# Filling an attention operand stack from DRAM by twelve gathers with repeated reads, in place of twenty plain ones

## The chip, the cores and the metric

The kernel runs on one core of a Trainium2 chip, as one launch. The metric is the device time in microseconds (us). The kernel before took 1272.2 us, the median of three runs (1271.71 to 1273.64).

## The reference

Sixteen independent batches of 256 tokens with 256 features pass through four layers: a low-rank adapter made from a condition vector, a graph attention with 20 neighbours, a transformer block with 16 heads of 16 channels, and a linear attention. The change touches only the scores of the transformer block's attention:

```python
q = (xm @ Wq + bq).reshape(B, S, NH, DH)      # NH = 16 heads, DH = 16 channels, S = 256 tokens
k = (xm @ Wk + bk).reshape(B, S, NH, DH)
q = q / DH
w = jnp.einsum('bqhc,bkhc->bhqk', q, k)
w = jax.nn.softmax(w, axis=-1)
```

## The kernel before, in words

Weights are loaded once and stay on chip. The batches go through in 16 slots (8 pairs of 2). A slot handles three batches at different depths: the attention and the MLP of one batch (steps marked A), the linear attention of the batch before it (L), and the first layers of the next batch (F, G). On every engine the order of the steps is written out by hand, in the tables `BEGIN`, `ORDER` and `END`, and each engine works strictly in that order, so that a step which waits holds up all that stands behind it on its engine.

The score product is done in bfloat16 at nearly float32 accuracy. Q and K are each split into three bfloat16 parts (`part`, the first the largest). Six products of parts are added up by one matmul with a contraction of 6 x 16 = 96 rows. For that, six blocks of 16 rows (one per product) must lie under one another in `stack[:, 0]` for Q and in `stack[:, 1]` for K. Block j holds part `SPLIT_Q[j]` of Q and part `SPLIT_K[j]` of K. A further two rows hold ones and the negated row maximum, for the second pass that feeds the exponential.

`fill_stack`, a step of the SyncE queue (SP), moves the parts there through DRAM. It stores each part to the DRAM tensor `scr` (L475, six DMAs of 128 KB a slot) as ACT or DVE finishes it. Then it gathers rows of 4 KB each (8 heads x 256 tokens in bfloat16) from `scr` into `stack` (L478). The heads go in two halves, i = 0 and i = 1; a half has 6 x 16 rows for Q and as many for K, thus 192 rows of 4 KB or 786 KB. A half's completion is counted on the semaphore `stacked[i]`.

On TensorE (PE) the step m0 takes the first half's rows, m0 to m3 work on heads 0 to 7 and m4 to m7 on heads 8 to 15. The steps m0 and m4 wait for the two halves:

```python
if u % 4 == 0:
    pe.wait_ge(*count(stacked[u // 4], it, s, 16 * N_STACK))
```

DVE takes the row maxima of each step (L1368). The maxima go back by SP as rows of `stack` (L502, one DMA has 8 rows of 512 B), and the same stack serves the steps e0 to e7, whose results ACT puts through the exponential (L1063). Between the steps A of PE stand matmuls on an identity (`VB<-ident`), whose results nobody reads.

Of the kernel before, what the change touches and what calls it, by code (L numbers as in the profile page):

```python
# [12 lines left out]
B, T, D = 16, 256, 256  # L13
# [4 lines left out]
DH = D // H  # L18
# [8 lines left out]
NEG = -9000000000000000.0  # L27
SLOTS = 2
PAIRS = B // SLOTS
SPLIT_Q = (0, 0, 1, 1, 0, 2)  # L30
SPLIT_K = (0, 1, 0, 1, 2, 0)
KS = DH * len(SPLIT_Q)
KM = KS + 2
HALF = H // 2
N_STACK = 6 + 4

# [160 lines left out]
def build(nc, x_in, cond_in, adj_in, w_in, v_in, r_in, s_in, low_in, out):  # L199
    ctx = ExitStack()  # L200
    with ctx:
# [121 lines left out]
        scr = nc.dram_tensor("scr", [2, 3, C * P, T], BF16, kind="Internal").ap()  # L323
# [38 lines left out]
        def count(sm, it, s, n, back=0):  # L362

            return sm, it * (SLOTS * n) + (s + 1 - back) * n
# [37 lines left out]
        def begun(it, s):  # L402

            return isinstance(it, int) and it == 0 and s == 0

        def each(name, stage, n):
            return {f"{name}{i}": (lambda it, s, i=i: stage(it, s, i)) for i in range(n)}
# [26 lines left out]
        @block.sync  # L434
        def _(sp):
            sp.dma_start(ct[:, :], cond_in).then_inc(ld_cond, 16)
            sp.dma_start(V[:, :], v_in).then_inc(ld_vec, 16)
            sp.dma_start(start_w, s_in[:, 0:2 * C * D]).then_inc(ld_start, 16)
            for p in range(4):
                sp.dma_start(low_w[p], low_in[p]).then_inc(ld_low[p], 16)  # L440
            sp.dma_start(x[:, :, :], x_in[0:1].rearrange("o p c t -> p (o c) t")).then_inc(ld_x, 16)
            sp.dma_start(W[:, 0:second], w_in[:, 0:second]).then_inc(ld_w[0], 16)
            sp.dma_start(R[:, :], r_in.to_broadcast([P, R_TOTAL])).then_inc(ld_row, 16)
            sp.wait_ge(*const.at("ones"))
            sp.dma_start(ones_d.rearrange("a (p n) -> (a p) n", n=2 * H * T // P), ones_b[:, :]).then_inc(ones_out, 16)
            sp.wait_ge(*pre_pe.at("low0"))
            sp.dma_start(adj, adj_in[0:1].rearrange("o (t p) n -> p (o t) n", p=P)).then_inc(ld_adj, 16)
            sp.dma_start(mod_w, s_in[:, 2 * C * D:].rearrange("p (c n) -> p c n", c=C)).then_inc(ld_mod, 16)
            sp.wait_ge(ones_out, 16)
            sp.wait_ge(*pre_pe.at("low1"))  # L450
            sp.dma_start(stack[KS:KM, 1, :, :].rearrange("p h t -> p (h t)"), ones_d).then_inc(ones_in, 16)
            sp.wait_ge(*pre_pe.at("low3"))
            sp.dma_start(W[:, second:], w_in[:, second:]).then_inc(ld_w[1], 16)

            def load_x(it, s):
                if begun(it, s):
                    return
                sp.wait_ge(*dve_low.prev(s, it, "x1"))
                sp.dma_start(x[:, :, :], x_in[bass.ds(it * SLOTS + s, 1)].rearrange("o p c t -> p (o c) t"))\
                    .then_inc(ld_x, 16)  # L460

            def load_adj(it, s):
                if begun(it, s):
                    return
                sp.wait_ge(*dve_adj.prev(s, it, "adjw"))
                sp.dma_start(adj, adj_in[bass.ds(it * SLOTS + s, 1)].rearrange("o (t p) n -> p (o t) n", p=P))\
                    .then_inc(ld_adj, 16)

            def fill_stack(it, s):
                for j, (ready, out_sem) in enumerate(((act_qk.at(s, it, "c1k"), first_out),  # L470
                                                      (act_att.at(s, it, "c2k"), first_out),
                                                      (dve_att.at(s, it, "ck"), third_out))):
                    sp.wait_ge(*ready)
                    for k in range(2):
                        sp.dma_start(scr[k, j].rearrange("(c p) t -> p c t", p=P), part[:, j, k]).then_inc(out_sem, 16)  # L475

                def gather(i, k, j, n, src):
                    sp.dma_start(stack[j * DH:(j + n) * DH, k, i * HALF:(i + 1) * HALF, :].rearrange("p h t -> p (h t)"),  # L478
                                 src).then_inc(stacked[i], 16)

                def rows_of(i, k, lo, hi):
                    src = scr[k, lo:hi].rearrange("j (c h) t -> (j c) h t", c=DH)
                    return src[:, i * HALF:(i + 1) * HALF, :].rearrange("p h t -> p (h t)")

                sp.wait_ge(*pe_att.prev(s, it, "e7"))
                sp.wait_ge(*count(first_out, it, s, 64))
                for i in range(2):
                    for j in range(4):
                        gather(i, 0, j, 1, rows_of(i, 0, SPLIT_Q[j], SPLIT_Q[j] + 1))
                        if j % 2 == 0:  # L490
                            gather(i, 1, j, 2, rows_of(i, 1, 0, 2))
                    gather(i, 0, 4, 1, rows_of(i, 0, 0, 1))
                    gather(i, 1, 5, 1, rows_of(i, 1, 0, 1))
                    if i == 0:
                        sp.wait_ge(*count(third_out, it, s, 32))
                    gather(i, 0, 5, 1, rows_of(i, 0, 2, 3))
                    gather(i, 1, 4, 1, rows_of(i, 1, 2, 3))

            def negmax(it, s, i):
                sp.wait_ge(*dve_att.at(s, it, f"lo{i}"))  # L500
                for j in range(2):
                    sp.dma_start(stack[KS + j:KS + j + 1, 0, i * HALF:(i + 1) * HALF, :], nmx[:, i, j, :])\  # L502
                        .then_inc(maxima[i], 16)

            def store(it, s):
                sp.wait_ge(*dve_lin.at(s, it, "out"))
                sp.dma_start(out[bass.ds(it * SLOTS + s, 1)].rearrange("o p c t -> p (o c) t"), lout[:, :, :])\
                    .then_inc(stored, 16)

            run(sp, "SP", {  # L510
                "x": load_x, "adj": load_adj, "stack": fill_stack, **each("neg", negmax, 2), "store": store})
            sp.wait_ge(stored, 16 * (B + 1))

# [93 lines left out]
        def _(pe):  # L607
# [206 lines left out]
            def att_max(it, s, u):  # L814
                if u % 4 == 0:
                    pe.wait_ge(*count(stacked[u // 4], it, s, 16 * N_STACK))
                if u >= 2:
# [733 lines left out]
```

## Time and profile before

| | |
|---|---|
| median of 3 runs | 1272.2 us |
| the profiled execution's own time | 1273.01 us |
| its span (first to last instruction) | 1271.3 us |
| mean granted TensorE clock | 0.991 of full |
| TensorE busy | 1152.5 us, 91% |
| VectorE busy | 871.9 us, 69% |
| ScalarE busy | 550.5 us, 43% |
| length of a slot in the middle of the run | 443.76 - 371.23 = 72.5 us |

The profile is of one execution. Busy time counts compute instructions only. SPq in the rows is the SyncE queue that issues DMAs; the duration of a DMA row is how long SyncE needed to issue it, and the time "to landing" runs from the start of the issue to the last completion.

### The profile page before, as it was taken

The numbers are of one execution on the slowest core, as the hardware profiler recorded it, in microseconds if no ns is written. First come the engines' busy times: TensorE is split into PE (matmuls) and PEld (weight loads), VectorE is DVE, ScalarE is ACT, GpSimd is POOL, SyncE is SP. The second block draws the span as 40 slices with busy tenths as digits, with TensorE's granted clock in tenths as the row PEclk, the third lists the DMA queues.
The fourth block names the chain that finished last, engine by engine and source line by source line (L and its number), as shares of the span: only waits on it lengthen the run. The fifth ranks groups of instructions, "written<-read, shape, count | busy, mean of one in ns | idle before, by whom it ended". The sixth has DMA issues, their size and how long they took to land.

```text
span 1271.3 us, 20256 instructions
## 1 busy us (share of the span) xinstructions
PE 1152.5 (91%) x8070; PEld 881.6 (69%) x8070; DVE 871.9 (69%) x1744; ACT 550.5 (43%) x926; POOL 123.1 (10%) x213
## 2 busy tenths in 40 slices
PE   6887999899999999999999999999999999998788
PEld 2655767677677767767776767767676776777477
DVE  2558485886959586785958587695958678595433
ACT  2034435263553536254453526355453626445332
POOL 1010101010100101010010101010010101001000
PEclk9899999999999999999999999999999999999899
DMA  9512030403012030302103030302203030300200
GB/s 376 223 49 50 24 76 5 88 16 83 24 52 55 12 84 13 84 24 77 31 27 80 1 92 16 84 24 56 51 18 86 5 86 22 77 8 26 59 9 9
DMA packets 49074, 72.51 MB, mean 57 GB/s; under 512 B 8258, under 2 KB 37586, under 8 KB 48082
## 3 DMA queue, kind: packets, MB, share of 16 engines
q1 hardware_dynamic: 48980, 71.21, 20.1%
q8 instruction: 64, 1.05, 0.4%
q14 instruction: 30, 0.25, 0.1%
HBM read 54.12 MB, written 16.79 MB: 56 GB/s over the span
## 4 chain that ended last, share of the span: by engine, by line
PE 48%; DVE 30%; issue 11%; POOL 3%; ACT 3%; SPq 2%; DMA 1%; DVEq 0%; POOLq 0%; ACTq 0%
PE VB L612 13%; PE SS L612 12%; PE FB L612 12%; PE LB L612 6%; DVE mx_ L1368 6%; POOL PR L598 3%; SPq L478 2%; DVE bias L1224 1%; DVE cond_ L1220 1%; DMA stack<-scr 1%; PE FB L780 1%; PE LB L638 1%; DVE x_ L1331 1%; DVE graph L1221 1%; DVE S L1288 1%
## 5 line engine op out<-in xcount | busy, mean ns | idle before, releaser
L1063 ACT ACTIVATE probs<-SS 128x1024 f32<-128x1024 f32 x128 | 124.0, 1026 | 121.9 <-PE SS L612 121.9
L612 PE MATMUL SS<-stack 98*128 98x256 bf16 (+1 forms) x1024 | 149.0, 274 | 29.4 <-ACT probs L1063 16.0
L1368 DVE TENSOR_REDUCE mx_<-SS 128x4 f32<-128x1024 f32 x128 | 149.9, 1211 | 2.8 <-PE SS L612 1.5
L612 PEld LDWEIGHTS SS<-stack 98*128 98x128 bf16 (+1 forms) x1024 | 90.4, 98 | 81.8 <-ACT probs L1063 31.8
L612 PE MATMUL SS<-xm_a,W 128*128 128x256 f32 x512 | 117.3, 382 | 0.1
L612 PE MATMUL VB<-big_a,W 128*128 128x256 f32 x512 | 115.8, 379 | 0.0
L612 PEld LDWEIGHTS SS<-xm_a,W 128*128 128x128 f32 x512 | 94.7, 190 | 17.2 <-issue 5.4
L598 POOL TENSOR_TENSOR PR<-PR,ri_f 128x640 f32<-128x640 f32 x32 | 40.7, 1271 | 668.5 <-DVE ri_f L1299 668.5
L612 PEld LDWEIGHTS VB<-big_a,W 128*128 128x128 f32 x512 | 96.2, 190 | 12.5
L1455 DVE SCALAR_TENSOR_TENSOR sil_l<-sil_l,xm_l 128x512 f32<-128x512 f32 x16 | 11.1, 692 | 87.7 <-ACT sil_l L1104 87.7
L612 PE MATMUL VB<-probs,vp 128*32 128x256 f32 x1024 | 68.5, 385 | 1.9 <-ACT probs L1063 0.2
L612 PE MATMUL FB<-graph,W 128*128 128x256 f32 x256 | 62.0, 385 | 3.4 <-DVE graph L1244 3.0
L612 PE MATMUL LB<-W,xm_l 128*128 128x256 f32 x256 | 63.5, 392 | 1.1 <-ACT xm_l L1026 1.1
L1079 ACT ACTIVATE big_a<-SS,V 128x256 f32<-128x256 f32 x128 | 53.3, 469 | 23.7 <-PE SS L612 23.5
L612 PE MATMUL FB<-xm_f,W 128*128 128x256 f32 x256 | 57.9, 379 | 1.3 <-ACT xm_f L1026 1.3
L612 PEld LDWEIGHTS FB<-graph,W 128*128 128x128 f32 x256 | 46.0, 190 | 12.5 <-DVE graph L1244 7.1
L612 PEld LDWEIGHTS FB<-xm_f,W 128*128 128x128 f32 x256 | 48.6, 190 | 8.0 <-issue 1.5
L612 PEld LDWEIGHTS LB<-W,xm_l 128*128 128x128 f32 x256 | 47.1, 194 | 10.1 <-ACT xm_l L1026 4.5
L1004 ACT ACTIVATE kt<-FB 128x128 f32<-128x128 f32 x16 | 4.4, 277 | 101.6 <-PE FB L612 101.6
L612 PE MATMUL VB<-ident 128*128 128x256 bf16 x320 | 48.3, 274 | 0.0
L612 PEld LDWEIGHTS VB<-probs,vp 128*32 128x32 f32 x1024 | 26.7, 109 | 30.1 <-ACT probs L1063 12.5
L780 PE MATMUL FB<-ident,PR 128*128 128x128 f32 x256 | 34.0, 276 | 14.2 <-POOL PR L598 14.2
(225 smaller groups left out, 2220.6 us busy)
## 6 DMA issues: line engine op xcount, KB each, us to landing
stack<-scr SPq DMA_DIRECT2D x256, 64.0 KB, 3.1
scr<-part SPq DMA_DIRECT2D x96, 128.0 KB, 1.9
stack<-scr SPq DMA_DIRECT2D x64, 128.0 KB, 3.1
graph<-in_adj SPq DMA_DIRECT2D x16, 440.0 KB, 3.3
W<-in_low SPq DMA_DIRECT2D x2, 2048.0 KB, 19.4
x<-in_x SPq DMA_DIRECT2D x16, 256.0 KB, 2.8
W<-in_w SPq DMA_DIRECT2D x1, 4096.0 KB, 16.7
out_x<-lout SPq DMA_DIRECT2D x16, 256.0 KB, 2.0
```

Source lines behind the costliest of these rows:

```text
L478: sp.dma_start(stack[j * DH:(j + n) * DH, k, i * HALF:(i + 1) * HALF, :].rearrange("p h t -> p (h t)"), src).then_inc(stacked[i], 16)
L598: pool.tensor_tensor(PR[:, t, :, 0:M], PR[:, t, :, 0:M], ri_f[:, t, :].unsqueeze(2).to_broadcast([P, 2 * H, M]), ALU.mult)\
L612: return pe.matmul(out_, lhsT, rhs, start=start, stop=stop)
L638: last = pe.transpose(bank[:, c * T + t * P:c * T + (t + 1) * P], src[:, t, c * P:(c + 1) * P], ident[:, :])
L780: last = pe.transpose(FB[:, g // 4, g % 4 * P:(g % 4 + 1) * P], PR[:, t, 4 * g:4 * g + 4, :].rearrange("p h m -> p (h m)"), ident[:, :])
L1063: act.activation(probs[:, u % 4, :, :].rearrange("p a t -> p (a t)"), SS[:, u % 2, :], ACT.Exp)\
L1079: last = act.activation(hid[:, m, :], AB[(i + 2) % 4][:, k * T:(k + 1) * T], ACT.Gelu, bias=vec("mb1")[:, m:m + 1])
L1220: dve.tensor_reduce(flat[0], edges, AX, ALU.add).then_inc(*dve_adj.inc("cond"))
L1221: dve.tensor_tensor(weighted, edges, row("wl").unsqueeze(1).to_broadcast([P, TT * 2 * M, NL]), ALU.mult)\
L1224: dve.tensor_reduce(flat[2], weighted, AX, ALU.add).then_inc(*dve_adj.inc("vb"))
L1288: dve.tensor_tensor(scores, scores, heads(bias), ALU.add).then_inc(*dve_gat.inc(f"a{t}"))
L1368: dve.tensor_reduce(mx2[:, :, 2 * u:2 * u + 2].rearrange("p t k -> p k t"), SS[:, u % 2, :].rearrange("p (k t n) -> p k t n", k=2, t=TT), ...
```

## The change

The order of the six products is changed, so that blocks that hold the same part lie next to each other. The blocks of one part are then filled by one DMA, whose source names the same 16 (or 32) rows of `scr` two or three times, by a leading dimension of step 0 (`to_broadcast`). Parts 0, 0, 0 of Q go to blocks 0 to 2, parts 0, 1, 0, 1 of K to blocks 1 to 4, parts 1, 1 of Q to blocks 3 and 4; the others are plain gathers as before. A half takes six DMAs in place of ten, and the same 192 rows of 4 KB are written. The order of the adding in the matmul changes with the blocks, but not its size.

```diff
-SPLIT_Q = (0, 0, 1, 1, 0, 2)
-SPLIT_K = (0, 1, 0, 1, 2, 0)
+SPLIT_Q = (0, 0, 0, 1, 1, 2)
+SPLIT_K = (2, 0, 1, 0, 1, 0)
...
-N_STACK = 6 + 4
+N_STACK = 6
...
-                def rows_of(i, k, lo, hi):
-                    src = scr[k, lo:hi].rearrange("j (c h) t -> (j c) h t", c=DH)
-                    return src[:, i * HALF:(i + 1) * HALF, :].rearrange("p h t -> p (h t)")
+                def rows_of(i, k, lo, hi, times):
+
+                    src = scr[k, lo:hi].rearrange("j (c h) t -> (j c) h t", c=DH)[:, i * HALF:(i + 1) * HALF, :]
+                    src = src.rearrange("p h t -> p (h t)")
+                    return src if times == 1 else src.unsqueeze(0).to_broadcast([times, (hi - lo) * DH, HALF * T])
...
                 for i in range(2):
-                    for j in range(4):
-                        gather(i, 0, j, 1, rows_of(i, 0, SPLIT_Q[j], SPLIT_Q[j] + 1))
-                        if j % 2 == 0:
-                            gather(i, 1, j, 2, rows_of(i, 1, 0, 2))
-                    gather(i, 0, 4, 1, rows_of(i, 0, 0, 1))
-                    gather(i, 1, 5, 1, rows_of(i, 1, 0, 1))
+                    gather(i, 0, 0, 3, rows_of(i, 0, 0, 1, 3))
+                    gather(i, 1, 1, 4, rows_of(i, 1, 0, 2, 2))
+                    gather(i, 0, 3, 2, rows_of(i, 0, 1, 2, 2))
+                    gather(i, 1, 5, 1, rows_of(i, 1, 0, 1, 1))
                     if i == 0:
                         sp.wait_ge(*count(third_out, it, s, 32))
-                    gather(i, 0, 5, 1, rows_of(i, 0, 2, 3))
-                    gather(i, 1, 4, 1, rows_of(i, 1, 2, 3))
+                    gather(i, 0, 5, 1, rows_of(i, 0, 2, 3, 1))
+                    gather(i, 1, 0, 1, rows_of(i, 1, 2, 3, 1))
```

On SP the rows of a slot's gathers change. This is the queue of the kernel before, from the gathers of a slot to the first rows of maxima behind them (a row gives the line, the tensors, the shape on the side of `stack`, and in brackets the semaphores waited for):

```order
L478 DMA stack<-scr 16x2048 [waits first_out,pe_att]
L478 DMA stack<-scr 32x2048
L478 DMA stack<-scr 16x2048 x2
L478 DMA stack<-scr 32x2048
L478 DMA stack<-scr 16x2048 x3
L478 DMA stack<-scr 16x2048 [waits third_out]
L478 DMA stack<-scr 16x2048 x2
L478 DMA stack<-scr 32x2048
L478 DMA stack<-scr 16x2048 x2
L478 DMA stack<-scr 32x2048
L478 DMA stack<-scr 16x2048 x5
L502 DMA stack<-nmx 1x8x256 [waits dve_att]
```

And this is the same stretch of the changed kernel:

```order
L478 DMA stack<-scr 48x1x2048 [waits first_out,pe_att]
L478 DMA stack<-scr 64x1x2048
L478 DMA stack<-scr 32x1x2048
L478 DMA stack<-scr 16x2048
L478 DMA stack<-scr 16x2048 [waits third_out]
L478 DMA stack<-scr 16x2048
L478 DMA stack<-scr 48x1x2048
L478 DMA stack<-scr 64x1x2048
L478 DMA stack<-scr 32x1x2048
L478 DMA stack<-scr 16x2048 x3
L502 DMA stack<-nmx 1x8x256 [waits dve_att]
```

The twenty gathers have become twelve, and four gathers stand ahead of the wait for the third parts where there were eight; nothing else moved on SP.

On PE, these rows from the step ahead of m0 to m4 stand in both kernels alike (in the shapes, the output's):

```order
L612 MATMUL FB<-x_,W 128x256 x3
L612 MATMUL SS<-stack 128x256 [waits act_mlp,stacked0]
L612 MATMUL SS<-stack 128x256 x7
L612 MATMUL FB<-graph,W 128x256 [waits dve_gat]
L612 MATMUL FB<-graph,W 128x256 x3
L612 MATMUL SS<-stack 128x256 [waits dve_att]
L612 MATMUL SS<-stack 128x256 x3
...
L612 MATMUL FB<-W,graph 32x128 x16
L612 MATMUL SS<-stack 128x256 [waits dve_att,stacked1]
L612 MATMUL SS<-stack 128x256 x3
```

Nothing moved there: the same steps wait for `stacked0` (m0) and `stacked1` (m4), with 96 in place of 160 counts a slot.

## Rows read from the trace of the kernel before

**Rows 1.** The page's busy times: us, share of the span, instructions.

```profile
PE 1152.5 (91%) x8070; PEld 881.6 (69%) x8070; DVE 871.9 (69%) x1744; ACT 550.5 (43%) x926; POOL 123.1 (10%) x213
```

**Rows 2.** PE in order of time, a middle slot: start, us, work, idle before.

```profile
382.63 1.89 PE L612 MATMUL FB<-x_,W 128*128 128x256 f32 x8
384.48 1.05 PE L612 MATMUL SS<-stack 96*128 96x256 bf16 x8
...
389.49 1.08 PE L612 MATMUL FB<-W,graph 128*32 128x128 f32 x32
390.51 0.61 PE L612 MATMUL SS<-stack 96*128 96x256 bf16 x4
```

**Rows 3.** SyncE's queue in that slot, in order of time.

```profile
377.16 9.24 SPq L478 DMA_DIRECT2D stack<-scr  x20
```

**Rows 4.** The tile `scr` around each half's last gather: issues (ns), then landing.

```profile
L478 SPq DMA_DIRECT2D stack<-scr x2: 418/419/420, 380.9 to 381.3; - x2
DMA to landing us min/median/max: 3.1/3.1/3.1
...
L478 SPq DMA_DIRECT2D stack<-scr x2: 419/420/420, 385.5 to 386.0; - x2
DMA to landing us min/median/max: 3.4/3.8/4.2
```

**Rows 5.** PE's own waits for gathers, whole run (tile `scr`): us, times.

```profile
  PE SS L612: 4.8, 9
```

**Rows 6.** DMA view, 377 to 392 us: packets by size, and the issues.

```profile
DMA packets 1250, 1.86 MB, mean 124 GB/s; under 512 B 352, under 2 KB 864, under 8 KB 1248
stack<-scr SPq DMA_DIRECT2D x16, 64.0 KB, 3.2
stack<-scr SPq DMA_DIRECT2D x4, 128.0 KB, 3.2
scr<-part SPq DMA_DIRECT2D x1, 128.0 KB, 1.9
```

**Rows 7.** DMA view, 253.6 to 257.0 us: GB/s in 40 slices of 0.085 us, packets, issues.

```profile
GB/s 0 0 0 0 0 0 0 0 0 0 0 0 0 0 0 12 37 0 0 0 0 0 0 12 37 0 0 0 0 0 0 0 0 0 0 0 0 0 0 0
DMA packets 32, 0.01 MB, mean 2 GB/s; under 512 B 16, under 2 KB 32, under 8 KB 32
stack<-nmx SPq DMA_DIRECT2D x2, 4.0 KB
```

**Rows 8.** SyncE's queue from 253.67 us; then L502's issues, whole run (ns min/median/max).

```profile
253.67 1.31 SPq L502 DMA_DIRECT2D stack<-nmx  x2
...
L502 SPq DMA_DIRECT2D stack<-nmx x64: 634/635/749, 104.6 to 1199.1; - x64
```

**Rows 9.** Windows: length, busy us by engine, PEclk, DMA share, GB/s.

```profile
3.60:4.90 1.30, 0.00 (x0) 0.00 (x0) 1.19 (x1) 1.28 (x3) 1.30 (x6) 1.00 0.90 343
6.00:10.00 4.00, 1.92 (x10) 1.88 (x10) 2.30 (x6) 0.00 (x0) 1.04 (x2) 1.00 1.04 442
378.00:380.00 2.00, 1.27 (x13) 0.92 (x10) 1.58 (x3) 0.27 (x1) 0.00 (x0) 1.00 0.55 174
386.00:388.00 2.00, 2.00 (x12) 1.66 (x12) 2.00 (x3) 0.00 (x0) 0.00 (x0) 1.00 0.93 137
```

**Rows 10.** The same columns, late in the run, around a long idle time of PE.

```profile
1170.00:1177.30 7.30, 2.65 (x14) 1.94 (x12) 6.26 (x13) 2.41 (x4) 3.00 (x3) 1.00 0.38 108
1177.30:1184.10 6.80, 5.33 (x16) 3.84 (x17) 0.70 (x2) 1.02 (x2) 0.00 (x0) 0.50 0.64 166
1194.30:1197.80 3.50, 3.50 (x12) 2.46 (x12) 1.62 (x3) 0.00 (x0) 0.00 (x0) 0.51 0.00 1
```

**Rows 11.** PE in order of time there, and like work in the middle slot.

```profile
380.83 1.97 PE L612 MATMUL LB<-W,xm_l 128*128 128x256 f32 x8
...
1177.66 1.11 PE L638 MATMUL LB<-ident,xn_l 128*128 128x128 f32 x4 [3.94 <-DVE xn_l L1326]
1179.88 3.78 PE L612 MATMUL LB<-W,xm_l 128*128 128x256 f32 x8 [1.11 <-ACT xm_l L1026]
```

## The prediction

> **What bounds the kernel now.** I read the page first: TensorE is busy for 1152.5 of 1271.3 us, VectorE for 871.9 [rows 1]. PE works in a fixed order, so the question is whether the gathers ever make it wait. PE in order of time, in a slot in the middle of the run, answers for the regular case [rows 2]: m0 starts at 384.48 when the projection ahead of it (382.63 + 1.89 = 384.52) is just ending, and m4 starts at 390.51 right behind the step before it. The reader is to see that neither row has idle time ahead of it.
>
> Then SyncE's queue and the landings. The twenty gathers start at 377.16 and take 9.24 us to issue, 0.462 each [rows 3]. The last of the first half is issued at 381.3 and lands 3.1 us later, at 384.4; the last of the second is issued at 386.0 and lands up to 4.2 us later, at 390.2 [rows 4]. So both halves land just in time: 0.1 us ahead of m0 and 0.3 us ahead of m4. Over the run PE itself waits for gathers for only 4.8 us, nine times [rows 5]. There is almost nothing to win by an earlier landing, and almost no cover if it comes later.
>
> **What the change removes.** Eight issues a slot of 0.462 us. For the first half: four issues fewer, 1.8 us; but three of the six are now of three dimensions on one side, as the DMAs of L502 are, which take 0.635 us against 0.42 to issue [rows 8, 4] and follow one another at about 0.68. That takes back 3 x 0.22 = 0.65, and leaves 1.2 us. It is hidden behind PE's other work except in the 4.8 us above, so it is worth 0 to 4.8 us in all. The wait for the third parts comes after four gathers, at about 377.16 + 3 x 0.68 + 0.46 = 379.7; the stores it waits for are done before. The other order of the products costs nothing, since the matmul has the same 96 rows.
>
> **What it adds: how many DMA engines carry a gather.** The bytes are the same. What differs is the shape: nine of a half's twelve blocks came from sources with 16 or 32 rows outermost, and now come from three sources whose outermost count is 3, 2 and 2. The trace has cases that show what the outermost count does. In the window from 377 to 392 us there are 22 DMAs in the list (16 + 4 + 1) or just before it, and 352 packets under 512 B [rows 6]: 22 x 16 = 352, sixteen small completion packets for each DMA whose outermost count is 16, 32 or 128. In the window around two DMAs of 8 rows of 512 B there are 32 packets, 16 data packets and 16 under 512 B [rows 7], thus 8 completions for each DMA and not 16. I read this as: a DMA with 8 rows outermost runs on 8 engines. By that, a source whose outermost count is 3 runs on 3 engines, and one with 2 on 2. No row shows a count of 3 or 2 against a destination of 48, 64 or 32 rows, so this is an inference.
>
> The Trainium skill, "DMA: Bandwidth & Descriptors", section "Why a DMA increments its semaphore by 16 and not by 1", says the same and more: the engine count is the largest number up to 16 that divides the outermost dimensions of both sides, and on a SyncE queue these are the lowest-numbered engines; its section "Rules for kernel authors" names a leading broadcast of step 0 as a case that confines a DMA. By it the count would be 3, 2 and 2, on shared engines; the completions of 8 agree with the first half, and no row here shows which engines are taken.
>
> **The sum.** I assume that the small DMAs share their engines: rows can't tell, and a fixed set that starts at the same engine is the plainest way (the other way is rival 3). The busiest engine then carries, for a half, 16 rows of the threefold gather (48/3), 32 of the next (64/2), 16 of the third (32/2) and 1 of each plain one: 67 rows of 4 KB in place of 12. For both halves it is 134.
>
> - Price of a row on one engine: a window of loads with 4 KB rows moves 343 GB/s at a DMA share of 0.90, so 0.90 x 16 x 4096 / 343,000 = 0.172 us; one of loads with long rows has 442 GB/s at 1.04, 0.154 us for 4 KB [rows 9]. The gathers themselves, with all 16 engines at work, give 0.207 (174 GB/s at 0.55) and at their end 0.445 (137 at 0.93). With two or three engines at work the memory is asked for far less, so I take 0.16, near the loads.
> - Start of the first packet: a DMA of three dimensions is issued at 253.67 and its packets appear in the sixteenth slice, 253.6 + 15 x 0.085 = 254.9 [rows 7, 8], 1.25 us after.
> - First half complete: 377.16 + 1.25 + 67 x 0.16 = 389.1, against m0 at 384.48: PE waits 4.6 us.
> - Second half: 377.16 + 1.25 + 134 x 0.16 = 399.85, against m4 at 390.51. PE would reach m4 at 384.48 + 4.6 + 6.0 = 395.1, and waits on for 4.7 us. In all m4 comes 9.3 us late.
>
> Behind m4 stand, on PE, everything to the slot's end, on DVE the maxima m4 to m7, then the two DMAs of maxima, e0 and all of ACT's exponentials; nothing of them can be done ahead, and PE has no work queued in front of m0 that would use the time. So the whole slot is longer by this.
>
> Clock: PE idles 3.94 us ahead of 1177.66 and the stretch that follows has a granted clock of 0.50, the level of 1.2 GHz; eight matmuls on `xm_l` take 3.78 us there against 1.97 at 2.4 GHz [rows 10, 11]. The new waits are longer. What runs slowly between m0 and m4 only shortens the second wait. After m4 a low stretch costs half its length: the two of the trace are 3.5 and 6.8 us long [rows 10], so 1.7 or 3.4 us, or nothing if the clock holds. I take 1.7.
>
> A slot: 9.3 + 1.7 = 11.0 us. The first and the last slot have the same rows in the same order, so 16 x 11.0 = 177. The profiled execution took 1273.0, 0.8 more than the median of the runs: 1273 + 177 - 1 = **1449 us**.
>
> **The rivals.**
>
> 1. *Few shared engines at about the loads' price* (the forecast), 0.72. Its own range: at 0.154 a row and no loss of clock m4 comes 8.5 us late, 1409 us; at 0.172 and 3.4 us of clock 14.4, 1502.
> 2. *The copies collide.* The engines of one gather read the same rows at the same time, and a row costs what it did in the gathers. At 0.207 the second half lands at 406.1, 15.6 us late, with clock 17.3 a slot: 1549 us. At 0.445, 438.0 and 1.7 more: about 2060. For it: the gathers' windows are slower for each busy engine than the loads'. Against it: there 16 engines read. 0.14.
> 3. *The gathers are spread after all*, because the split goes by all rows, or because the small DMAs go to different engines. In the second form the busiest engine has some 32 rows for a half: 378.4 + 33 x 0.16 = 383.7 and 378.4 + 66 x 0.16 = 389.0, both in time. Then only the issue time shows: 4.8 us of PE's waits fall away at most, 1268 us (faster, 0.07), or nothing where the memory and not the issue paces the gathers (the landing grows from 3.1 to 4.2 us over them [rows 4]): 1272 us (same, 0.04). This is the case on the other side; it decides if the busiest engine has fewer than about (390.5 - 378.4) / 0.16 = 75 rows for both halves. The eight completions speak against the first form, nothing in the rows against the second.
> 4. *In between*: more engines than the outermost count, but not all, so that m4 is a few us late: 1300 to 1390 us, 0.03.
>
> **How the numbers follow.** A difference under 0.2% (2.5 us) can't be told from none here. Faster is rival 3's first outcome, 0.07; same its second, 0.04; slower the rest, 0.89. The range holds nearly all of rival 1 and the lower part of rival 2: 1395 to 1630, with 0.09 each left for it above, and rival 3 and 4 below.
>
> **What would show it.** In the changed kernel's trace: SyncE issues twelve gathers in about 7 us; the packets under 512 B are 3 x 16 + 3 + 2 + 2 = 55 for a half, not 6 x 16 = 96; the DMA's GB/s fall to 50 to 80 over some 21 us; PE has an idle row of 4 to 5 us ahead of m0 and of 2 to 5 ahead of m4, and low clock in every slot; a slot is 83 to 84 us. It is wrong if the second half lands within 13 us of the first gather (rival 3), and off in size if a row costs over 0.2 us (rival 2) or the clock stays up. The single step that decides is the number of engines, and which.

## The result, and the profile after

The changed kernel takes 1485.4 us (median of 4 runs, 1481.6 to 1501.4) against 1272.3 (4 runs, 1271.7 to 1273.6) for the one before on the same chip: ratio 1.170, 95% interval 1.161 to 1.178. It is 213 us slower; the prediction said 1449, 177 slower. The profiled execution took 1485.08 us, its span is 1483.4 and its mean granted clock 0.93.

The page, first the busy times that answer to [rows 1], then packets, the chain's engines and lines, and the group of m0 to m7 (idle time and what ended it behind the last bar):

```profile
PE 1201.3 (81%) x8070; PEld 911.7 (61%) x8070; DVE 877.0 (59%) x1744; ACT 550.4 (37%) x926; POOL 123.1 (8%) x213
...
DMA packets 45713, 72.48 MB, mean 49 GB/s; under 512 B 4898, under 2 KB 34226, under 8 KB 44722
...
DMA stack<-scr 15%; SPq L478 12%; PE SS L612 10%; PE VB L612 10%; PE FB L612 7%; PE LB L612 4%; DVE mx_ L1368 3%; POOL PR L598 3%; PE FB L780 1%; DVE bias L1224 1%; DVE cond_ L1220 1%; DVE x_ L1331 1%; DVE graph L1221 1%; DVE S L1288 1%; DVE mx_f L1290 1%
...
L612 PE MATMUL SS<-stack 98*128 98x256 bf16 (+1 forms) x1024 | 172.9, 306 | 193.4 <-DMA stack<-scr 172.0
```

PE has the same 8070 matmuls, 49 us more busy time (a matmul at the lower clock counts longer), and waits for gathers for 172.0 us where it waited for 4.8 [rows 5]. The gathers and their issue are 27% of the chain that ended last.

SyncE's queue and PE in order of time, in the slot that answers to [rows 2, 3] (start, us, work, idle before):

```profile
432.28 12.88 SPq L478 DMA_DIRECT2D stack<-scr  x12
```

```profile
437.75 1.89 PE L612 MATMUL FB<-x_,W 128*128 128x256 f32 x8
448.06 1.89 PE L612 MATMUL SS<-stack 96*128 96x256 bf16 x8 [8.43 <-DMA stack<-scr]
449.74 3.62 PE L612 MATMUL FB<-graph,W 128*128 128x256 f32 x8
...
458.61 0.61 PE L612 MATMUL SS<-stack 96*128 96x256 bf16 x4 [2.12 <-DMA stack<-scr]
...
460.99 1.89 PE L612 MATMUL FB<-graph,W 128*128 128x256 f32 x8
```

m0 now starts 15.8 us after the slot's first gather and m4 26.3 us after it; before it was 7.3 and 13.35 [rows 2, 3]. Both starts were released by a landing, so they tell the landings too. m4 is 13.0 us late, and 16 x 13.0 = 208 of the 213 us. PE's two waits are 10.55 us of the 13.0; the other 2.4 are matmuls between m0 and m4 that ran at the lower clock. Behind m4 the clock is full again (460.99: 1.89 us for eight matmuls that took 3.62 at 449.74). The slot is an ordinary one: over the 16 slots m0 starts 14.7 to 16.2 us after the first gather and m4 25.2 to 26.8.

How many engines work is seen in the windows of that slot (length, busy us of PE, PEld, DVE, ACT, POOL, granted clock, DMA share, GB/s), which answer to [rows 9]:

```profile
436.00:437.00 1.00, 1.00 (x6) 0.90 (x6) 0.78 (x2) 0.00 (x0) 0.00 (x0) 1.00 0.93 143
437.00:438.00 1.00, 1.00 (x7) 0.87 (x6) 0.15 (x2) 0.00 (x0) 0.00 (x0) 1.00 0.55 90
438.00:439.00 1.00, 1.00 (x6) 0.90 (x5) 0.97 (x2) 0.00 (x0) 0.00 (x0) 1.00 0.16 41
...
440.00:442.00 2.00, 0.00 (x0) 0.00 (x0) 0.87 (x3) 0.63 (x1) 0.00 (x0) 1.00 0.19 76
442.00:444.00 2.00, 0.00 (x0) 0.00 (x0) 0.00 (x0) 0.00 (x0) 0.00 (x0) 0.94 0.25 80
444.00:446.00 2.00, 0.00 (x0) 0.00 (x0) 0.00 (x0) 0.00 (x0) 0.00 (x0) 0.50 0.25 88
446.00:448.00 2.00, 0.00 (x0) 0.00 (x0) 0.00 (x0) 0.00 (x0) 0.00 (x0) 0.50 0.17 64
...
452.00:454.00 2.00, 2.00 (x8) 1.31 (x7) 0.60 (x2) 0.00 (x0) 0.00 (x0) 0.50 0.13 53
454.00:456.00 2.00, 2.00 (x36) 1.65 (x37) 2.00 (x3) 0.00 (x0) 0.00 (x0) 1.00 0.13 51
```

A share of 0.19 is three engines of 16, 0.13 is two. Three move 76 GB/s, two 51 to 53, so one moves 25.5 GB/s: a row of 4 KB each 0.16 us. The completions agree: in the window from 432 to 460 us there are 142 packets under 512 B. 32 of them come before 436, where no gather can have landed yet, from two stores to `scr`; that leaves 110 = 2 x 55 for the gathers.

```profile
DMA packets 1040, 1.86 MB, mean 66 GB/s; under 512 B 142, under 2 KB 654, under 8 KB 1038
```

And the first rows of the slot, in the view of the DMAs from 433.5 to 435.5 us, in slices of 0.05 us:

```profile
GB/s 0 0 0 0 0 0 246 0 0 0 0 0 0 0 0 0 0 0 0 0 0 0 0 0 0 82 164 0 82 164 0 82 164 0 82 164 0 82 164 0
DMA packets 18, 0.07 MB, mean 37 GB/s; under 512 B 0, under 2 KB 0, under 8 KB 18
```

At 433.8, 1.5 us after the first issue, three rows start (246 GB/s in 0.05 us are 12.3 KB). Nothing more starts until 434.75: each engine's first row takes about 0.95 us here. Then three rows start every 0.15 or 0.16 us. The threefold gather runs on three engines, and that is read here directly.

The first rows are not that slow in every slot. Each of these two windows holds just the three first rows, in this slot and in the one whose first gather is issued at 603.74. The whole time of a packet is counted where it starts, which is why a share can be over 1:

```profile
433.78:433.88 0.10, 0.00 (x0) 0.00 (x0) 0.10 (x1) 0.00 (x0) 0.00 (x0) 1.00 1.83 123
605.24:605.34 0.10, 0.00 (x0) 0.00 (x0) 0.10 (x1) 0.00 (x0) 0.00 (x0) 1.00 0.32 123
```

They give 1.83 x 16 x 0.1 / 3 = 0.98 us a row and 0.32 x 16 x 0.1 / 3 = 0.17 us. In the second slot m0 starts 618.43 - 603.74 = 14.7 us after the first gather, not 15.8. Over the run the first rows took 0.16 to 1.1 us; the first packet came 1.5 us after the issue in twelve slots and 1.8 to 2.3 in four.

The Trainium skill, "DMA: Bandwidth & Descriptors", section "Why a DMA increments its semaphore by 16 and not by 1", takes the engine count as the largest up to 16 that divides both sides' outermost dimensions, and the lowest-numbered engines for a SyncE queue. The trace agrees on the counts, 3, 2 and 2, by share and by completions. It also agrees that the DMAs share their engines (the share stays at 0.13, two engines, from 450 to 456); which numbers these engines have, no run shows.

### The profile page after: what moved, and what is told of

It reads as the page before. It is cut to its first block, busy times and chain, and to the rows that moved or that the text cites. A ratio compares the mean times of both kernels' runs of the same rounds, so it can differ in the third digit from the quotient of the medians.

```text
span 1483.4 us, 20128 instructions
## 1 busy us (share of the span) xinstructions
PE 1201.3 (81%) x8070; PEld 911.7 (61%) x8070; DVE 877.0 (59%) x1744; ACT 550.4 (37%) x926; POOL 123.1 (8%) x213
## 3 DMA queue, kind: packets, MB, share of 16 engines
q1 hardware_dynamic: 45620, 71.20, 14.7%
## 4 chain that ended last, share of the span: by engine, by line
PE 35%; DVE 22%; DMA 16%; SPq 13%; issue 10%; POOL 3%; ACT 1%; DVEq 0%; POOLq 0%; ACTq 0%
DMA stack<-scr 15%; SPq L478 12%; PE SS L612 10%; PE VB L612 10%; PE FB L612 7%; PE LB L612 4%; DVE mx_ L1368 3%; POOL PR L598 3%; PE FB L780 1%; DVE bias L1224 1%; DVE cond_ L1220 1%; DVE x_ L1331 1%; DVE graph L1221 1%; DVE S L1288 1%; DVE mx_f L1290 1%
## 5 line engine op out<-in xcount | busy, mean ns | idle before, releaser
L612 PE MATMUL SS<-stack 98*128 98x256 bf16 (+1 forms) x1024 | 172.9, 306 | 193.4 <-DMA stack<-scr 172.0
L612 PEld LDWEIGHTS SS<-stack 98*128 98x128 bf16 (+1 forms) x1024 | 101.4, 108 | 258.2 <-DMA stack<-scr 182.9
L612 PEld LDWEIGHTS SS<-xm_a,W 128*128 128x128 f32 x512 | 94.7, 190 | 17.2 <-issue 5.4
L612 PE MATMUL FB<-graph,W 128*128 128x256 f32 x256 | 85.8, 495 | 1.5 <-DVE graph L1244 1.5
L612 PEld LDWEIGHTS FB<-graph,W 128*128 128x128 f32 x256 | 63.2, 260 | 14.4 <-DVE graph L1244 2.2
L612 PE MATMUL VB<-ident 128*128 128x256 bf16 x320 | 52.9, 292 | 0.0
L612 PEld LDWEIGHTS VB<-probs,vp 128*32 128x32 f32 x1024 | 26.7, 109 | 29.8 <-ACT probs L1063 12.2
## 6 DMA issues: line engine op xcount, KB each, us to landing
W<-in_w SPq DMA_DIRECT2D x1, 4096.0 KB, 16.1
```

What stands on the lines that cost most here:

```text
L612: return pe.matmul(out_, lhsT, rhs, start=start, stop=stop)
```

## The experiments

The first four did parts of the change; the next four asked what made the first half later than the sum; three more separated the causes, and one is another way to save issues. "First landing" is m0's start after the slot's first gather where m0 waited for it, in one slot in the middle of the run, and in brackets the lowest and highest over the 16 slots; "in time" means that m0 waited for under 2 us in any slot, as in the kernel before. A slot's cost is the difference of the medians over 16. Rows are those of a half on the busiest engine. The diffs are against the changed kernel, or against the kernel before where the text says so. Repeated lines in them are written as loops, and the counts of the semaphores, which follow the number of DMAs, are left out.

| kernel | rows first/second | first landing | us (before, same chip) | ratio, 95% interval | a slot |
|---|---|---|---|---|---|
| all plain, new order | 12/12 | in time | 1274.4 (1274.8) | 1.000, 0.998 to 1.002 | 0 |
| only Q's threefold | 25/25 | 11.9 (10.6 to 12.6) | 1367.8 (1274.8) | 1.072, 1.068 to 1.077 | 5.8 |
| only K's twofold | 40/40 | 13.3 (13.1 to 16.1) | 1411.0 (1274.8) | 1.107, 1.103 to 1.112 | 8.5 |
| both of Q | 39/39 | 12.6 (12.1 to 13.1) | 1378.8 (1274.8) | 1.082, 1.077 to 1.087 | 6.5 |
| other rows, same counts | 67/67 | 15.6 (14.5 to 16.1) | 1489.6 (1275.2) | 1.169, 1.165 to 1.172 | 13.4 |
| first half only | 67/12 | 18.1 (17.6 to 18.4) | 1471.3 (1275.2) | 1.154, 1.151 to 1.158 | 12.3 |
| second half only | 12/67 | in time | 1416.0 (1275.3) | 1.110, 1.105 to 1.116 | 8.8 |
| first half only, second waits | 67/12 | 14.3 (14.3 to 15.5) | 1422.5 (1275.3) | 1.115, 1.111 to 1.120 | 9.2 |
| Q's threefold, 4 KB apart | 25/25 | 11.5 (11.5 to 12.7) | 1364.0 (1275.2) | 1.070, 1.067 to 1.074 | 5.6 |
| before, other source | 12/12 | in time | 1274.9 (1275.3) | 0.999, 0.997 to 1.002 | 0 |
| before, rows six partitions apart | 12/12 | 9.1 (9.0 to 10.5) | 1350.9 (1275.3) | 1.059, 1.055 to 1.063 | 4.7 |
| runs of parts, 14 gathers | 12/12 | in time | 1268.5 (1275.2) | 0.995, 0.993 to 0.997 | -0.4 |

**The new order with plain gathers.** The changed order of products, every gather plain, twenty issues.

```diff
-                    gather(i, 0, 0, 3, rows_of(i, 0, 0, 1, 3))
-                    gather(i, 1, 1, 4, rows_of(i, 1, 0, 2, 2))
-                    gather(i, 0, 3, 2, rows_of(i, 0, 1, 2, 2))
+                    for j in (0, 1, 2): gather(i, 0, j, 1, rows_of(i, 0, 0, 1, 1))
+                    for j in (1, 3): gather(i, 1, j, 2, rows_of(i, 1, 0, 2, 1))
+                    for j in (3, 4): gather(i, 0, j, 1, rows_of(i, 0, 1, 2, 1))
```

> The new order of the six products alone: each repeated gather is put back as two or three plain ones, ten gathers a half. Theory (the repeat confines a gather to 3 or 2 engines that all gathers share, and everything else of the change is free): the busiest engine has 12 rows a half again, both halves land in time, 1272 us, within 3. Rival (something in the new order of the blocks or rows costs, in the matmul or in the landing): clearly over 1275.

1274.4 against 1274.8: no difference. PE waits for gathers for as long as before [rows 5]:

```profile
  PE SS L616: 4.6, 9
```

The order costs nothing; the whole loss comes with the repeated gathers.

**Q's threefold gather alone.** Of the change only the first repeated gather; the others are plain, 8 a half.

```diff
+                    gather(i, 0, 0, 3, rows_of(i, 0, 0, 1, 3))
+                    for j in (1, 3): gather(i, 1, j, 2, rows_of(i, 1, 0, 2, 1))
+                    for j in (3, 4): gather(i, 0, j, 1, rows_of(i, 0, 1, 2, 1))
```

> Only the threefold gather of Q stays repeated, the others are plain, eight gathers a half. Theory: the busiest engine has 16 + 9 = 25 rows a half, 50 in both, 8 us of rows at 0.16 each, which with 1.5 to 5.2 us of start lands the second half 9.5 to 13.2 us after the first gather, where m4 asks for it after 13.35: 1268 to 1275 us. Rival (a repeated gather is slow in itself, whatever it shares, by about a third of the 13 us a slot): 1330 to 1350 us.

1367.8 us, 5.8 a slot: a clear miss, beyond the rival's 1350 too. By start and 0.16 a row, 25 rows would have landed in time. The windows of its middle slot (first gather at 402.44) show what the sum left out:

```profile
405.00:407.00 2.00, 2.00 (x12) 1.64 (x11) 0.61 (x2) 1.02 (x2) 0.00 (x0) 1.00 0.71 166
...
409.00:411.00 2.00, 0.80 (x4) 0.38 (x2) 1.97 (x4) 0.63 (x1) 0.00 (x0) 1.00 1.07 148
...
413.00:415.00 2.00, 0.63 (x6) 0.57 (x7) 0.00 (x0) 0.00 (x0) 0.00 (x0) 1.00 0.19 57
```

While the plain gathers run, all 16 engines are busy and the sum is 148 to 166 GB/s: 1.07 x 16 x 4.096 / 148 = 0.47 us a row. When only three engines are left, the share is 0.19. So rows are dear as long as all engines run. If that holds for the few engines too, which have more rows to carry, it explains the delay; the windows are means over all 16 engines and can't tell, the run with a wait, below, can.

**K's twofold gather alone, and both of Q.** The same way, with only the named gathers repeated.

```diff
# K's twofold alone: 9 gathers a half
+                    gather(i, 1, 1, 4, rows_of(i, 1, 0, 2, 2))
# both of Q: 7 gathers a half
+                    gather(i, 0, 0, 3, rows_of(i, 0, 0, 1, 3))
+                    gather(i, 0, 3, 2, rows_of(i, 0, 1, 2, 2))
```

> Only the repeated gather of K (2 x 32 rows) stays, the others are plain, nine gathers a half. Theory: 32 + 8 = 40 rows a half on the busiest engine, 80 in both, 12.7 us. With the start that the prediction took (first packet 1.25 to 1.5 us after the first issue) m4 is 0.9 us late, 1287 us; with the 5.2 us that the changed kernel shows ahead of its full pace, 4.6 us late, 1346 us. Rival (the gathers don't share engines, only the longest counts, 33 and 66 rows): 12 us after the first gather, no wait, 1272 us.

> The two repeated gathers of Q stay (3 x 16 and 2 x 16 rows), K is plain, seven gathers a half. If they share the lowest engines: 16 + 16 + 7 = 39 rows a half, 78 in both, 12.4 us, and m4 is 0.6 us late with a start of 1.5 us (1282 us) or 4.2 with one of 5.2 (1341 us). If each gather took engines of its own: 16 + 8 rows a half and no wait, 1268 to 1273 us. Against the run with the threefold gather alone this tells sharing from a cost of each gather.

1411.0 and 1378.8 us, both far over the expected. Neither fits "unshared" engines either. The time from the first half's landing to the second's tells more than the totals. In the changed kernel it is 458.61 - 448.06 = 10.55 us for 67 rows on the busiest shared engine, 0.157 a row. If the threefold gather and the twofold ones had engines of their own, the busiest would have had some 33 rows and the gap would have been about 5.3 us. So the engines are shared, and the row price of the prediction holds where nothing else runs. What these runs missed by lies in the first half.

**Other rows at the same counts.** The three repeated sources name different rows, with outermost counts 3, 2 and 2 as before; the stack holds other rows of the parts. In the diff `apart(i, k, part, step, times, parts)` names the rows of `parts` parts, from `part` on, `times` times over, each time `step` elements further on.

```diff
-                    gather(i, 0, 0, 3, rows_of(i, 0, 0, 1, 3))
-                    gather(i, 1, 1, 4, rows_of(i, 1, 0, 2, 2))
-                    gather(i, 0, 3, 2, rows_of(i, 0, 1, 2, 2))
+                    gather(i, 0, 0, 3, apart(i, 0, 0, 8 * H * T, 3, 1))
+                    gather(i, 1, 1, 4, apart(i, 0, 0, 3 * C * P * T, 2, 2))
+                    gather(i, 0, 3, 2, apart(i, 0, 1, 3 * C * P * T, 2, 1))
```

> The changed kernel with its repeated sources replaced by different rows at the same outermost counts 3, 2 and 2 (steps to other rows instead of steps of 0), so that no row is read twice in a DMA; the stack then holds other rows of the parts, so the scores are not the reference's. My theory now (rows are dear while sixteen-engine gathers run beside them, whoever reads what): unchanged, 1475 to 1495 us, the first half landing 15.7 us after the first gather. The rival that copies of the same rows collide: the first half lands at 12.0 us, and 3.7 us a slot come back: about 1425 us.

1489.6 us, ratio 1.169 as the changed kernel's 1.170. Reading a row twice is not what costs; the outermost count is. The Trainium skill, "DMA: Bandwidth & Descriptors", section "Rules for kernel authors", gives the leading broadcast of step 0 as an example of a small outermost dimension; these two runs, at equal time with and without step 0, agree that the count matters and not the step.

**Repeats in the first half alone.** The second half by ten plain gathers, behind the first half's six.

```diff
+                    if i == 0:
                         gather(i, 0, 0, 3, rows_of(i, 0, 0, 1, 3))
...
+                    else:
+                        for j in (0, 1, 2): gather(i, 0, j, 1, rows_of(i, 0, 0, 1, 1))
...
```

> Repeated gathers for the first half alone, the second half by ten plain gathers as before. If a 4 KB row costs 0.16 us whatever runs beside it (as predicted): the first half lands 1.5 + 67 x 0.16 = 12.2 us after the first gather, m0 is 4.9 us late, 1272 + 16 x 4.9 = 1351 us. If a row costs about 0.4 us while the second half's sixteen-engine gathers run beside it (until some 10.5 us) and 0.16 after: the first half lands at about 18 us, m0 10.6 us late, about 1443 us.

The first half lands at 442.75 - 424.67 = 18.1 us, where cheap rows would give 12.2 and dear ones 18. With the second half's gathers back on all 16 engines, the first half lands 2.3 us later than in the changed kernel. Windows and PE rows of its middle slot:

```profile
430.00:436.00 6.00, 2.02 (x10) 1.44 (x8) 2.86 (x5) 0.63 (x1) 0.00 (x0) 0.85 0.94 137
436.00:440.00 4.00, 0.00 (x0) 0.00 (x0) 0.00 (x0) 0.00 (x0) 0.00 (x0) 0.50 0.13 51
```

```profile
442.75 1.89 PE L622 MATMUL SS<-stack 96*128 96x256 bf16 x8 [10.73 <-DMA stack<-scr]
444.43 3.59 PE L622 MATMUL FB<-graph,W 128*128 128x256 f32 x8
...
450.71 0.61 PE L622 MATMUL SS<-stack 96*128 96x256 bf16 x4
```

For six microseconds all engines are at work at 0.94 x 16 x 4.096 / 137 = 0.45 us a row, then two (a share of 0.13) at 0.16. The total, 1471.3, is over the 1443 expected, because the clock term comes in: m4 starts 7.96 us after m0 instead of 6.0, at a clock of 0.50 between them. 10.8 + 1.9 = 12.7 a slot, measured 12.3.

**Repeats in the second half alone.** The mirror of it.

> The mirror of the run with repeats in the first half: the first half by ten plain gathers, the second half repeated, so that the plain gathers are nearly all done when its rows run. If rows are slow only beside sixteen-engine gathers: the second half's first gather is issued 4.6 us after the slot's first, its 67 rows take 0.16 us each after a start of 1.5 us, with 1 to 3 us more for its own plain gathers: it lands 17 to 20 us after the slot's first gather, m4 is 3.5 to 6.5 us late, and the clock takes up to 1.9 us more: 1327 to 1405 us. If the repeated gathers are slow of themselves (0.25 us a row in either half, as in the first): it lands at 23 us, m4 is 9.5 us late: 1424 us or more.

1416.0 us; above the first forecast's upper bound by 11 and below the other's 1424. m4 waits for the landing:

```profile
427.87 1.08 PE L622 MATMUL FB<-W,graph 128*32 128x128 f32 x32
435.05 1.03 PE L622 MATMUL SS<-stack 96*128 96x256 bf16 x4 [6.10 <-DMA stack<-scr]
...
438.86 3.18 PE L622 MATMUL FB<-graph,W 128*128 128x256 f32 x8
```

435.05 - 415.54 = 19.5 us after the slot's first gather, 6.2 late; over the slots it is 19.5 to 21.3, at the upper end of the 17 to 20 expected or over it, and below the 23 of rows that are slow of themselves. The slot is 8.8 us longer, so 2.6 us are the clock's (FB takes 3.18 us after m4, 1.89 at full clock). I had allowed 1.9.

**The same with a wait.** One line more than the run with repeats in the first half: SyncE waits for the first half before it issues the second.

```diff
+                    if i == 1:
+                        sp.wait_ge(*count(stacked[0], it, s, 16 * N_STACK[0]))
```

> The kernel with repeats in the first half alone (1471.3 us), and SyncE waits for the first half's landing before it issues the second half's plain gathers. Nothing but this wait is added. If the plain gathers that run beside them make the rows of the repeated ones slow: the first half lands at 12 to 13 us in place of 18, the second 7.3 us after it at about 20 us, m4 is 6.5 us late, and with up to 1.9 us of clock the kernel takes 1376 to 1407 us, faster than without the wait. If not: the first half lands at 18 us as before, the second at 25.5, m4 is 12 us late, 1465 us or more.

1422.5 against 1471.3 us: a wait, and nothing else, makes this kernel 49 us faster. The first half lands at 512.55 - 498.22 = 14.3 us in the slot shown and at up to 15.5 in others, in place of 17.6 to 18.4. The first window holds the three first rows, the others show that only three own plain gathers run beside the few engines, for two microseconds.

```profile
499.72:499.82 0.10, 0.00 (x0) 0.00 (x0) 0.10 (x1) 0.00 (x0) 0.00 (x0) 1.00 0.79 123
...
502.00:503.00 1.00, 1.00 (x6) 0.90 (x6) 0.84 (x2) 0.00 (x0) 0.00 (x0) 1.00 0.77 139
503.00:504.00 1.00, 1.00 (x6) 0.87 (x6) 0.15 (x2) 0.00 (x0) 0.00 (x0) 1.00 0.55 119
504.00:506.00 2.00, 1.58 (x8) 1.05 (x6) 1.93 (x4) 0.00 (x0) 0.00 (x0) 1.00 0.12 49
506.00:508.00 2.00, 0.00 (x0) 0.00 (x0) 0.82 (x3) 0.63 (x1) 0.00 (x0) 0.91 0.12 49
```

It was expected at 12 to 13. The first rows took 0.79 x 16 x 0.1 / 3 = 0.42 us here, 0.3 more than 0.16, and two microseconds at 0.36 and 0.30 us a row cost another 1.0: 12.2 + 0.3 + 1.0 = 13.5. The 0.8 us that are left are not explained. The time is 15 us over the 1407 expected, 1.0 us a slot; the later landing covers that. That the rows of the few engines are dear because of what runs beside them is shown by this run.

**Where the rows lie in DRAM.** The kernel with only Q's threefold gather, its sources 4 KB apart instead of 8; other bytes of the same parts are read.

```diff
-                    src = scr[k, lo:hi].rearrange("j (c h) t -> (j c) h t", c=DH)[:, i * HALF:(i + 1) * HALF, :]
-                    src = src.rearrange("p h t -> p (h t)")
+                    if hi - lo == 1:
+                        src = scr[k, lo].rearrange("(x h) t -> x (h t)", h=HALF)[i * DH:(i + 1) * DH]
+                    else:
+                        src = scr[k, lo + i].rearrange("(x h) t -> x (h t)", h=HALF)
```

> The kernel in which only the threefold gather of Q is repeated (1367.8 us), with every gather's source rows taken 4 KB apart instead of 8 KB apart; it reads other bytes of the same parts, so the scores are not the reference's. If the spacing of the rows in DRAM makes them slow: the first half lands in time and the kernel takes about 1272 us. If it is the number of engines and what runs beside them: unchanged, about 1365 us.

1364.0 us, ratio 1.070 against 1.072. The spacing is not the cause.

**Another source.** The kernel before, its gathers reading rows of an input tensor 132 KB apart; the scores are of other numbers.

```diff
+                    rows = (hi - lo) * DH
+                    at = (i * 6 + k * 3 + lo) * 1024
+                    src = bass.AP(tensor=adj_in.tensor, offset=adj_in.offset + at, ap=[[33 * 1024, rows], [1, 1024]])
```

> The kernel before, with the gathers reading rows of 4 KB from an input tensor (the adjacency), 132 KB apart, in place of the parts just stored; the scores are therefore not the reference's. The time stays at 1268 to 1275 us in either case, since issue paces the landings; the windows decide. If the source (a small region, just written) makes the gathers' rows dear: the DMA share between the gathers' start and end falls from 0.8 to 1.0 to under 0.6 at the same bytes, and a gather lands sooner than 3.1 to 4.2 us after its issue. If it is the number of rows in flight or the destination: shares of 0.8 to 1.0 at 137 to 176 GB/s, as before.

1274.9 us. The slot's first gather is issued at 379.18, 2.0 us later than in [rows 3], so its windows stand against those of the kernel before two microseconds earlier. Here are two of this run:

```profile
380.00:382.00 2.00, 1.27 (x13) 0.90 (x10) 1.59 (x3) 0.25 (x1) 0.00 (x0) 1.00 0.62 174
...
386.00:388.00 2.00, 1.59 (x12) 1.04 (x11) 1.97 (x5) 0.63 (x1) 0.00 (x0) 1.00 0.93 168
```

And here the same two of the kernel before:

```profile
378.00:380.00 2.00, 1.27 (x13) 0.92 (x10) 1.58 (x3) 0.27 (x1) 0.00 (x0) 1.00 0.55 174
...
384.00:386.00 2.00, 1.72 (x12) 1.01 (x11) 1.97 (x5) 0.63 (x1) 0.00 (x0) 1.00 1.01 156
```

A row costs 0.23 and 0.36 us with the other source, against 0.21 and 0.42. So the source may have a small part in the price late in a slot, but with another one the rows are still over twice as dear as 0.16. That the parts were just stored, or lie close together, is not the main cause.

**Another destination.** The kernel before, the sixteen rows of a block written six partitions apart, by twelve gathers a half (K's gathers of 32 rows are split in two).

```diff
-                    sp.dma_start(stack[j * DH:(j + n) * DH, k, i * HALF:(i + 1) * HALF, :].rearrange("p h t -> p (h t)"),
+                    sp.dma_start(stack[j:KS:6, k, i * HALF:(i + 1) * HALF, :].rearrange("p h t -> p (h t)"),
```

> The kernel before, with every block's sixteen rows written to partitions six apart in place of sixteen neighbours (both operands alike, so the products are the same), by twelve plain gathers of 16 rows a half. The issue time grows by 0.9 us a half. If the destination (sixteen neighbouring partitions at a time) makes the rows dear: the DMA share between the gathers' start and end falls to under 0.6 at the same GB/s, and a gather lands sooner than 3.1 to 4.2 us after its issue; the kernel takes 1272 to 1290 us by the issue time alone. If not: shares of 0.8 to 1.0, landings as before or later, and 1285 to 1300 us.

1350.9 us, beyond both ranges, and it says nothing certain on the destination. SyncE's queue, then a window, show why:

```profile
400.79 15.65 SPq L478 DMA_DIRECT2D stack<-scr  x24
```

```profile
410.00:412.00 2.00, 2.00 (x14) 1.80 (x13) 1.49 (x2) 0.00 (x0) 0.00 (x0) 1.00 0.37 105
```

With a step between partitions each issue takes 0.59 us in place of 0.42, and 24 of them 15.65 us, 3.2 us more a half where 0.9 was expected; the last gather is issued 6.4 us later than before [rows 3], and the second half lands at m4's start, 417.99 - 400.79 = 17.2 us. A row costs 0.37 x 16 x 4.096 / 105 = 0.23 us, less than 0.45, but the gathers come at 105 GB/s and not at 140 to 170, so fewer rows are likely in flight at a time. Whether the price belongs to the number of rows in flight or to the destination stays open.

**Saving issues with all engines.** If fewer issues are wanted, the products can be ordered so that neighbouring parts lie next to each other: a run of two or three parts is one plain gather of 32 or 48 rows, outermost count a multiple of 16.

```diff
-SPLIT_Q = (0, 0, 0, 1, 1, 2)
-SPLIT_K = (2, 0, 1, 0, 1, 0)
+SPLIT_Q = (0, 1, 2, 1, 0, 0)
+SPLIT_K = (0, 1, 0, 0, 1, 2)
...
+                    gather(i, 0, 3, 1, rows_of(i, 0, 1, 2, 1))
+                    gather(i, 1, 0, 2, rows_of(i, 1, 0, 2, 1))
+                    gather(i, 0, 4, 1, rows_of(i, 0, 0, 1, 1))
+                    gather(i, 1, 2, 1, rows_of(i, 1, 0, 1, 1))
+                    gather(i, 0, 5, 1, rows_of(i, 0, 0, 1, 1))
                     if i == 0:
                         sp.wait_ge(*count(third_out, it, s, 32))
+                    gather(i, 0, 0, 3, rows_of(i, 0, 0, 3, 1))
+                    gather(i, 1, 3, 3, rows_of(i, 1, 0, 3, 1))
```

> Another order of the products, in which runs of neighbouring parts stand in neighbouring blocks of the stack: Q parts 0 1 2 1 0 0, K parts 0 1 0 0 1 2. Seven plain gathers a half, two of 48 rows and one of 32, nothing read twice in a DMA, outermost counts all multiples of 16. Issue takes about 3.2 us a half against 4.6. If issue paces the landings: halves land 1.4 and 2.8 us earlier, and the 4.8 us in which PE waits for gathers fall away: 1267 to 1272 us. If the memory paces them: no earlier landing, the same as before, 1272 us.

1268.5 us against 1275.2, ratio 0.995 (0.993 to 0.997): faster than the kernel before, by 4 to 9 us. Its queue, PE's waits for gathers, and a window:

```profile
374.77 6.45 SPq L478 DMA_DIRECT2D stack<-scr  x14
```

```profile
  PE SS L613: 0.9, 2
```

```profile
378.00:380.00 2.00, 2.00 (x10) 1.62 (x9) 0.88 (x2) 0.37 (x1) 0.00 (x0) 1.00 0.89 238
```

Issuing takes 6.45 us in place of 9.24 [rows 3] and the waits fall from 4.8 us to 0.9 [rows 5]. That is 3.9 of some 6.7 us, near the lower end of what the interval allows (0.33%, 4 us); where the rest comes from, if it is more, is not shown. The gathers now come at up to 238 GB/s, 0.89 x 16 x 4.096 / 238 = 0.25 us a row, so 137 to 176 was not a ceiling of this memory path.

## Why the prediction was right, and where it was off

- **The other order costs nothing**: right, 1274.4 against 1274.8.
- **Removed issues are worth 0 to 4.8 us**: about right; the run with fourteen plain gathers gained 4 to 9 us. But SyncE did not issue the twelve in about 7 us: they took 12.88. The chain that ended last puts 12% on this issue, but no loss by it shows: the second half's 67 rows followed the first's at 0.157 us each (10.55 us), so the engines, and not SyncE, set the pace.
- **Engines by the outermost count, 3, 2 and 2**: right; three rows at a time in the DMA view, shares of 0.19 and 0.13, 110 completions for both halves.
- **Shared engines**: right; the gap between the halves is 10.55 us for 67 rows. Rivals 3 and 4 (spread, or more engines) fall by it. They lay below the range and had 0.14 between them, not the 0.09 that the prediction says was left below.
- **The row price, 0.16 us**: right only where few engines run alone (25.5 GB/s each). The gap between the halves was predicted as 67 x 0.16 = 10.7 us and measured as 10.55.
- **The first half at 12.0 us after the first gather**: this is the step that failed; it was 15.8 in the slot shown, 14.7 to 16.2 over the slots. The term that was too small is 67 x 0.16, one price for every row. The 3.8 us are three parts. The first packet came at 1.5 us and not 1.25 (0.25). The first row took 0.95 us and not 0.16 (0.8); slots with quick first rows lack this part. And rows cost more than 0.16 while plain gathers run beside them. By the windows a row costs 0.93 x 16 x 4.096 / 143 = 0.43 us in 436 to 437, 0.40 and 0.26 in the next two, 0.2 in 442 to 446 and 0.17 to 448. What each window loses against 0.16, its length times (1 - 0.16 / price), is 0.6, 0.6, 0.4, 0.4, 0.3 and 0.2 us, together 2.5, near the 2.75 that are left. This is an estimate: the prices are means over all rows of a window, not those of the few engines alone.
- **Rival 2** said that rows cost 0.207 to 0.445 because copies collide. Its prices occur, but for a part of the slot only and by another mechanism: with other rows at the same counts nothing changed (1489.6 us), with the plain gathers held back some 3 us a slot came back (1471.3 to 1422.5).
- **m4 late by 9.3 us**: it was 13.0; the whole of the first half's error (3.8) was carried on, since the second half queues behind it on the same engines.
- **The clock, 1.7 us a slot**: about 0. The low stretch, 0.50 from about 444 to 454, ended before m4 (458.61). What of it lay between m0 and m4 only shortened the second wait (to 2.12 us from the 4.7 predicted), as the prediction said of that stretch. After m4, where it had taken 1.7, the clock was full. Where no second wait swallowed it, it did cost: 1.9 us with repeats in the first half alone, 2.6 in the second.
- **The size**: 16 x (9.3 + 1.7) = 177 was forecast; 16 x (13.0 + 0) = 208 by the slot, 213 by the medians. Two errors of opposite sign, +3.7 and -1.7 a slot, left 32 of the 36 us by which the forecast was short. 1485.4 lies in the range, and also in the forecast's own 1409 to 1502, but the upper end of that came from 0.172 a row and 3.4 us of clock, and neither was so: that the number is as near as 36 us is in part luck.
- **The signs**: 55 completions a half and a second wait of 2 to 5 us (2.12) came as named. The first wait was 8.43 us and not 4 to 5, and the slot 517.80 - 432.28 = 85.5 us and not 83 to 84.

What stays open: why a row is dear when all engines gather. It is not the repeats or the spacing, and at most in small part the source; the number of rows in flight and the destination were not told apart.

## What to carry to other kernels

Count a DMA's engines before its issues: an outermost count of 3 turned 16 engines into three, and three such DMAs in a row shared two of them. Merge transfers so that the outermost dimension stays a multiple of 16 (here runs of neighbouring parts), or keep them plain. A price per row measured with few engines at work isn't the price beside sixteen-engine transfers, and an engine's first row can cost up to 1.1 us in place of 0.16. If both kinds must be there, holding them apart in time can pay: the wait saved 49 of the 196 us that the repeats in the first half had cost.

## What the runs showed of the hardware

- In the changed kernel an engine's first row of 4 KB in a slot took 0.16 to 1.1 us (0.98 in the slot at 432.28, 0.17 in the one at 603.74), the rows behind it 0.16 while few engines ran.
- A row took 0.16 us with two or three engines at work, and 0.43 to 0.47 on all of them when sixteen gathered at 137 to 148 GB/s; with 48-row gathers the same queue reached 238 GB/s at a share of 0.89 (0.25 us a row).
- Two microseconds with plain gathers beside them held up the few engines in the run with the wait: over all rows of these windows a row took 0.36 and 0.30 us, at 139 and 119 GB/s.
- SyncE's issue isn't of constant length. An issue of a gather took up to 5.3 us in the changed kernel, and the twelve took 12.88 us instead of some 7. That happened only in the two kernels with 134 rows a slot on the busiest engine (12.88 and 12.71 us for twelve), not with 79 or 80 (8.27 for sixteen, 8.85 for eighteen). That the few engines' queues were full is my reading of this and is not shown. The tile `scr` in the changed kernel (ns, min/median/max):

```profile
L478 SPq DMA_DIRECT2D stack<-scr x192: 320/627/5320, 89.3 to 1386.5; - x192
```

- A step between the destination's partitions raised an issue from 0.42 to 0.59 us.
